# Layer-0 attention on eight Trainium2 cores: score matmuls on two row tiles, and softmax denominators carried by full transposes

## The chip, the cores and the metric

The kernel runs on the eight cores of one Trainium2 chip. All cores do the same work in layer 0 and each its own part of layer 1. The metric is the device time of one execution in microseconds (us), that of the slowest core; lower is better. The median of three runs of the kernel before is 497.73 us (496.81 to 498.98).

## The reference, cut to what matters

Two layers, each of attention plus a feed-forward branch on a layer norm of x [1, 1024, 256]. The change touches the attention of layer 0: 16 heads of 16 dimensions, causal, with rotary positions.

```python
Qr = _rope(Qh, cos, sin)                       # [heads, 1024, 16]
Kr = _rope(Kh, cos, sin)
scores = jnp.einsum('bhqd,bhkd->bhqk', Qr, Kr) * DH ** (-0.5)
scores = jnp.where(causal, jnp.finfo(scores.dtype).min, scores)
pattern = jax.nn.softmax(scores, axis=-1)
heads = jnp.einsum('bhqk,bhkd->bqhd', pattern, Vh).reshape(b, t, d)
return heads @ Wo.T
```

Everything else (the sign-weight feed-forward of layer 0, the attention of layer 1 with its two kinds of scores, the mixture of 32 experts) is computed as before.

## The kernel before, in words

`build` runs three blocks one after the other. `project_layer0` normalizes x, projects queries, keys and values, rotates the first two, splits them into a high and a low part (fp32r) and stores the parts to device memory (`q_stack`, `k_stack`). `attend_layer0` is the attention of layer 0. `layer1` is the rest. All cores run the first two blocks on all 1024 tokens.

A score is the product of three stacked parts (high times high, and the two cross terms, 3 x 16 rows) and two more rows that subtract the row's maximum: 50 rows of contraction per head. `load_pair` fetches a pair of heads by eight DMAs: head 0 to partitions 0 to 49, head 1 to partitions 64 to 113. The queries of both heads share one buffer; in the kernel before the keys of each head have a buffer of their own, whose other rows are zero, so that a matmul over all 128 partitions gives the scores of one head alone. The buffers are parts of `spare`, `xT_hi` and `xT_lo`, three sets in a ring (`NB` = 3): the load of pair n waits until the exponentials' scores of pair n-3 are done. The zeros are set once by GpSimd memsets, and `load_pair` waits for them through the semaphore `cleared`.

For each of the 8 pairs of heads TensorE does these steps, in an order that `attention_plan` writes out beforehand from a table of costs and due times; the order is a fixed list, and each engine follows its own:

- `max` (12 steps, line 839): queries by keys, two matmuls (one per head) of 128, 256, 384 or 512 columns into two banks; on a diagonal block two bf16 matmuls add the mask (line 821). VectorE reduces both banks to row maxima (line 774). Two slots of banks alternate.
- `shift`: the maxima are transposed (line 871), split by ScalarE and VectorE (lines 742 and 784) and written by four DMAs into the two last rows of the query stack (line 717).
- `exp` (9 steps, 11 blocks, line 892): keys by queries, again two matmuls per block and the mask on diagonal blocks; ScalarE takes the exponential into SBUF (line 755). Three banks rotate.
- `mix` (line 911, fp32): values by probabilities, for a group of four heads, each head on 32 columns of the array (128*32 in the profile). A head has 16 value columns and 16 columns of ones, so its 32 output rows are 16 rows of sums of values and 16 rows that all hold the denominator.
- Per group and half of the queries (8 times), a chain in bank 7: ScalarE copies the mixture out (line 763), `sum` brings one denominator row per head to the partitions of the queries by four fp32 matmuls against columns of the identity (line 921; two records each in the trace), VectorE inverts them (line 796), `spread` brings the inverse back to 32 rows per head by 16 fp32 matmuls of a broadcast column with the identity (line 931), and VectorE multiplies (line 801).

Up to the first `exp`, the matmuls of the feed-forward's second half (`down`, line 861) stand between the `max` steps. At the end four `join` steps project the heads (line 947).

Of the kernel before, what the change touches and what calls it, by code (L numbers as in the profile page):

```python
# [17 lines left out]
F32 = mybir.dt.float32  # L18
F32R = mybir.dt.float32r
# [6 lines left out]
P = 128  # L26
# [76 lines left out]
def build(nc, d):  # L103

    with ExitStack() as ctx:
        def sb(name, shape, dt=F32, on=ctx):
            return on.enter_context(nc.sbuf_tensor(name, shape, dt))

        ident = sb("ident", [P, P])
        ident_bf = sb("ident_bf", [P, P], BF16)  # L110
        mask_bf = sb("mask_bf", [P, P], BF16)

        xT_hi, xT_lo = sb("xT_hi", [P, KT, T], F32R), sb("xT_lo", [P, KT, T], F32R)
        acc = sb("acc", [P, KT, T])
        xn = acc[:].rearrange("p k t -> p (k t)").rearrange("p (j d) -> p j d", j=NT)

        bank = ctx.enter_context(nc.psum_tensor("bank", [P, 8, CH], F32))
        rope_scratch = {
            n: nc.dram_tensor(f"{n}_stack", (H0, MEMORY_ROWS, T), F32, kind="Internal").ap() for n in "qk"}

        early = {
            "wk_raw": sb("wk_raw", [P, KT * CH]),
            "xqT": sb("xqT", [P, KT, NQ]), "x_own": sb("x_own", [NQ, D]),
            "wk_in": ctx.enter_context(nc.semaphore("wk_in")),
            "pair_in": [ctx.enter_context(nc.semaphore(f"pair_in{n}")) for n in range(3)],
            "wo_in": ctx.enter_context(nc.semaphore("wo_in")),
        }

        x = sb("x", [P, NT, D])
        v_all = sb("v_all", [P, NT, H0, 2 * DH0])  # L130
        spare = sb("spare", [P, 5, T], F32R)

        q_buf = [spare[:, 0, :], xT_hi[:, 0, :], xT_hi[:, 1, :]]
        k_buf = [[spare[:, 1, :], spare[:, 2, :]], [xT_lo[:, 0, :], xT_lo[:, 1, :]], [spare[:, 3, :], spare[:, 4, :]]]
        early["wo"] = sb("wo", [P, NG, D])
        with ExitStack() as a:
            ffn = project_layer0(nc, d, a, sb, bank, x, acc, xT_hi, xT_lo, ident, ident_bf, mask_bf, v_all,
                                 spare, rope_scratch, q_buf, k_buf, early)
        heads = sb("heads", [P, NG, T])

        work = sb("work", [P, HSLOT0 * NE0 - 2, CH])
        joins = Joins(nc, ctx, sb)
        with ExitStack() as b:
            attend_layer0(nc, b, sb, bank, ident, ident_bf, mask_bf, v_all, rope_scratch, heads, q_buf, k_buf,
                          acc[:].rearrange("p k (c t) -> p (k c) t", c=NC), early["pair_in"], work, x, ffn, xT_hi,
                          xT_lo, d, early["wo"], joins, early)
        room = Room(work)
        l1 = Layer1(nc, ctx, room)
        with ExitStack() as e:
            layer1(nc, d, e, sb, bank, room, x, v_all, spare, heads, ident, mask_bf, xT_hi, xT_lo, xn, early, l1, joins)  # L150
# [82 lines left out]
def load_pair(sp, rope_scratch, pair, q, k, loaded):  # L233


    for h in range(2):
        for which, dst in (("q", q), ("k", k[h])):
            src, hi, top = rope_scratch[which][2 * pair + h], HI_ROW[which], h * STACK
            sp.dma_start(dst[top:top + DH0, :].bitcast(F32), src[hi:hi + DH0, :]).then_inc(loaded, 16)
            sp.dma_start(dst[top + DH0:top + STACK_ROWS, :].bitcast(F32), src).then_inc(loaded, 16)  # L240


def project_layer0(nc, d, ctx, sb, bank, x, room, xT_hi, xT_lo, ident, ident_bf, mask_bf, v_all, spare,
                   rope_scratch, q_buf, k_buf, early):


# [41 lines left out]
    v_projected, v_copied, v_cleared = sem("v_projected"), sem("v_copied"), sem("v_cleared")  # L288
    up_done, relu_done, hid_hi_done = sem("up_done"), sem("relu_done"), sem("hid_hi_done")
    hid_lo_done = [sem("hid_lo_by_pool"), sem("hid_lo_by_dve")]  # L290
    stored, cleared = sem("stored"), sem("cleared")

    STEPS = 3
    NU = NC * UT
# [2 lines left out]
    with nc.Block() as block:  # L297
        @block.sync
        def _(sp):
# [24 lines left out]
                             .bitcast(F32)).then_inc(stored, 16)  # L324

            sp.wait_ge(stored, STORES * 16)
            sp.wait_ge(cleared, 1)
            load_pair(sp, rope_scratch, 0, q_buf[0], k_buf[0], early["pair_in"][0])

        @block.scalar  # L330
# [96 lines left out]

        @block.gpsimd
        def _(pool):
            nc.gpsimd.memset(spare[:].bitcast(F32), 0.0).then_inc(cleared, 1)  # L430
            pool.wait_ge(w_hi_done, 1)
            nc.gpsimd.tensor_tensor(w_lo[:], w[:], w_hi[:].bitcast(F32), ALU.subtract).then_inc(w_lo_done, 1)
            pool.wait_ge(signs_done, 2)
            nc.gpsimd.memset(v_all[:], 1.0).then_inc(v_cleared, 1)
            for m in range(4):
                pool.wait_ge(rot_hi_done, m + 1)
                nc.gpsimd.tensor_tensor(part_lo[:, m, :], rot[m % 2][:], part_hi[:, m, :].bitcast(F32),
                                        ALU.subtract).then_inc(rot_lo_done, 1)
# [178 lines left out]
def attend_layer0(nc, ctx, sb, bank, ident, ident_bf, mask_bf, v_all, rope_scratch, heads, q_buf, k_buf,  # L617
# [29 lines left out]
    for n, unit in enumerate(EXP_UNITS):  # L647
# [8 lines left out]
    mixture = room[:, 0, :]  # L656
    probs_room = work
    probsT = [probs_room[:, n, :] for n in range(HSLOT * NE_ - 2)] + [room[:, 2, :], room[:, 3, :]]
    inv = buf("inv", [P, 2, TPC * GH])
    hid_hi, hid_lo, down_sign, down_scale, out_scale = ffn  # L660
    ffn_out, ffn_scaled = buf("ffn_out", [P, 2, D]), buf("ffn_scaled", [P, 2, D])

# [2 lines left out]
    shifted = [sem(f"shifted{n}") for n in range(2)]  # L665
    scored_T, exped, mixed = sem("scored_T"), sem("exped"), sem("mixed")
    mixture_out, summed, inverted, spread = (sem(n) for n in ("mixture_out", "summed", "inverted", "spread"))
    averaged = sem("averaged")
    cleared, down_done, down_copied, down_scaled, x_added = (
        sem(n) for n in ("cleared", "down_done", "down_copied", "down_scaled", "x_added"))  # L670

    MAX_FORMS = [(score_chunks(i)[c][1], score_chunks(i)[c][0] + score_chunks(i)[c][1] == (i + 1) * P)
                 for i, c in MAX_UNITS]
# [28 lines left out]
    with nc.Block() as block:  # L702
        @block.sync
        def _(sp):
            for pair in range(1, NB):

                sp.wait_ge(cleared, pair + 1)
                load_pair(sp, rope_scratch, pair, q_buf[pair], k_buf[pair], pair_in[pair])
            sp.dma_start(early["wk_raw"][:], d["w_k1"][0]).then_inc(early["wk_in"], 16)
            for p in range(NPR):  # L710
# [53 lines left out]

        @block.vector
        def _(dve):
            for name, at in DVE_STEPS:
                if name == "max":
                    p, n = at
# [22 lines left out]
                elif name == "invert":  # L792
                    e = at[0] * NC + at[1]

                    dve.wait_ge(summed, e + 1)
                    nc.vector.reciprocal(inv[:, e % 2, :], bank[:, O_BANK, 0:TPC * GH]).then_inc(inverted, 1)
                else:
                    g, c = at

# [4 lines left out]
        @block.gpsimd  # L804
        def _(pool):

            nc.gpsimd.memset(xT_hi[:, 0, :].bitcast(F32), 0.0).then_inc(cleared, 1)
            nc.gpsimd.memset(xT_lo[:].bitcast(F32), 0.0).then_inc(cleared, 1)
            nc.gpsimd.memset(xT_hi[:, 1, :].bitcast(F32), 0.0).then_inc(cleared, 1)
            for n in range(NT):  # L810
                pool.wait_ge(down_copied, n + 1)
                nc.gpsimd.tensor_tensor(ffn_scaled[:, n % 2, :], ffn_out[:, n % 2, :], down_scale[:], ALU.mult
# [3 lines left out]

        @block.tensor
        def _(pe):
            def masked(h, out, transposed, last):
                a, b = ident_bf[:], mask_bf[:]  # L820
                done = nc.tensor.matmul(out, *((b, a) if transposed else (a, b)), start=False, stop=True)  # L821
# [3 lines left out]
            for name, at in PE_STEPS:  # L825
                if name == "max":
# [9 lines left out]
                    diagonal = low + w == (i + 1) * P  # L836
                    for h in range(2):
                        out = bank[:, S_BANK + slot_of(p, n) + h, 0:w]
                        last = nc.tensor.matmul(out, q[:, i * P:(i + 1) * P], k[h][:, low:low + w], start=True,  # L839
                                                stop=not diagonal)  # L840
                    if diagonal:
                        for h in range(2):
# [31 lines left out]
                elif name == "exp":  # L874
# [8 lines left out]
                    for m, (j, c) in enumerate(EXP_UNITS[n]):  # L883
# [3 lines left out]
                        for h in range(2):  # L887
                            if m == 0 and t + h >= 3:

                                pe.wait_ge(exped, t + h - 2)  # L890
                            out = bank[:, E_BANK + (t + h) % 3, col:col + end - first]
                            last = nc.tensor.matmul(out, k[h][:, j * P:(j + 1) * P], q[:, first:end], start=True,  # L892
                                                    stop=not diagonal)
                            if final and not diagonal:
                                last.then_inc(scored_T, 1)
                        if diagonal:
# [19 lines left out]
                elif name == "sum":  # L916
# [1 line left out]
                    e = at[0] * NC + at[1]  # L918
                    pe.wait_ge(mixture_out, e + 1)
                    for b in range(TPC):  # L920
                        last = nc.tensor.matmul(bank[:, O_BANK, b * GH:(b + 1) * GH], mixture[:, b * P:(b + 1) * P],
                                                ident[:, DH0:P:2 * DH0], start=True, stop=True)
                    last.then_inc(summed, 1)
                else:

                    e = at[0] * NC + at[1]
                    pe.wait_ge(inverted, e + 1)
                    for b in range(TPC):
                        for h in range(GH):
                            wide = inv[:, e % 2, b * GH + h:b * GH + h + 1].to_broadcast([P, 2 * DH0])  # L930
                            last = nc.tensor.matmul(bank[32 * h:32 * h + 32, O_BANK, b * P:(b + 1) * P], wide, ident[:],
                                                    start=True, stop=True)
                    last.then_inc(spread, 1)


# [1003 lines left out]
```

## Time and profile before

| what | value |
|---|---|
| median of 3 runs | 497.73 us (496.81 to 498.98) |
| profiled execution, slowest core (core 2) | span 513.9 us |
| spans of the eight cores in it | 488.1 to 513.9 us |
| core 7 of it, read throughout below | span 493.6 us, mean granted clock 0.948 |
| busy, page of core 2 | TensorE 446.4 us (87%), VectorE 296.6 us (58%), ScalarE 188.7 us (37%), GpSimd 77.6 us (15%) |

Of the profiled execution no time but its spans is shown. Cores 2 and 3 of it ran at a mean granted clock of 0.90 and took some 513 us, the six others 488 to 495 us at 0.94 to 0.955. How to read it: `attend_layer0` lies between 68 and 273 us of core 7's span. Times are us from the start of that core's span. A row of the timeline gives start, length, engine, line, operation, tiles, tile of the array (128*128 or 128*32), shape and count. The length of a matmul row reaches to the modelled end of its last matmul, so that rows of TensorE overlap; what a step costs in a dense stretch is the distance from its start to the start of the next row.

### The profile page before, as it was taken

Reading aid. Unit: us, or ns where it says so; the run is one execution under the profiler, and the core shown is the slowest. Engines: PE = TensorE matmul, PEld = TensorE weight load, DVE = VectorE, ACT = ScalarE, POOL = GpSimd, SP = SyncE. Lnnn points to the kernel's source line nnn. Section 1 sums busy time; section 2 is a strip of 40 time slices with the busy share of each in tenths; the row PEclk is TensorE's granted clock in tenths of the full one; section 3 lists DMA queues with packets and bytes.
Section 4 is the critical chain, followed back from the end, with each engine's and each line's share of the span. In section 5 each row is a group of like instructions: output and inputs, shape, how many; then the busy total and the mean of one; then the engine's idle time right before and its main releaser. Section 6 shows DMA issues by size and latency. Waiting matters only on the chain. (4 is left out here: it accounts for less than half of the span.)

```text
span 513.9 us, 6696 instructions; the slowest of 8 cores (488.1 to 513.9 us)
## 1 busy us (share of the span) xinstructions
PE 446.4 (87%) x2576; PEld 311.9 (61%) x2576; DVE 296.6 (58%) x550; ACT 188.7 (37%) x339; POOL 77.6 (15%) x58
## 2 busy tenths in 40 slices
PE   1479669689799999999997928889999999999997
PEld 1369458566556556555565826557777677667764
DVE  4679956277366566463118799977653852412332
ACT  1435501256345555546612621532324314312111
POOL 3245654300000000000001143212101100000000
PEclk9999969889899899899999969878888888888999
DMA  7716322101011021000007812031211111400263
GB/s 206 264 41 200 134 58 94 39 0 56 21 55 45 24 62 35 38 0 3 1 1 244 262 41 84 1 123 32 72 42 41 41 42 41 155 0 0 76 212 122
DMA packets 13022, 38.63 MB, mean 75 GB/s; under 512 B 2656, under 2 KB 4576, under 8 KB 12704
## 3 DMA queue, kind: packets, MB, share of 16 engines
q1 hardware_dynamic: 12992, 38.22, 23.9%
q8 instruction: 20, 0.33, 0.3%
q14 instruction: 10, 0.08, 0.1%
HBM read 33.62 MB, written 4.59 MB: 74 GB/s over the span
## 5 line engine op out<-in xcount | busy, mean ns | idle before, releaser
L774 DVE TENSOR_REDUCE b_maxes<-bank 128x2 f32<-128x1024 f32 (+2 forms) x96 | 89.6, 956 | 53.1 <-PE bank L839 27.5
L755 ACT ACTIVATE work<-bank 128x512 f32<-128x512 f32 x140 | 76.3, 596 | 77.6 <-PE bank L821 54.6
L1709 PE MATMUL bank<-xT_hi,spare 128*128 128x512 f32 x128 | 47.0, 437 | 9.9 <-DVE work L1553 9.4
L911 PE MATMUL bank<-work,v_all 128*32 128x512 f32 (+3 forms) x372 | 39.0, 497 | 0.1
L1709 PEld LDWEIGHTS bank<-xT_hi,spare 128*128 128x128 f32 x128 | 27.2, 213 | 16.5 <-issue 10.2
L1670 POOL TENSOR_TENSOR spare<-wk_raw,spare 128x1024 fp32r<-128x1024 f32 x4 | 9.6, 2395 | 181.1 <-ACT spare L1424 181.1
L1460 ACT COPY heads<-bank 128x512 f32<-128x512 f32 x16 | 9.4, 584 | 60.2 <-PE bank L1787 60.1
L839 PE MATMUL bank<-spare 128*128 128x512 f32 (+3 forms) x72 | 21.1, 384 | 10.7 <-DMA spare<-k_stack 10.7
L1802 PE MATMUL bank<-heads,acc 128*128 128x512 f32 (+3 forms) x64 | 29.0, 605 | 0.0
L1617 DVE CUSTOM_DVE_ANT_0 work<-bank,work 128x1024 f32<-128x1024 f32 x16 | 19.6, 1222 | 15.0 <-PE bank L1778 11.8
L1743 PE MATMUL bank<-work,xqT 128*128 128x384 f32 (+1 forms) x80 | 27.8, 494 | 0.0
L1709 PE MATMUL bank<-xT_lo,spare 128*128 128x512 f32 x64 | 27.2, 426 | 0.0
L892 PE MATMUL bank<-spare 128*128 128x512 f32 (+3 forms) x72 | 23.0, 410 | 4.7 <-DMA spare<-b_shift_lo 4.7
L1787 PEld LDWEIGHTS bank<-ident,work 128*128 128x128 f32 x128 | 17.7, 158 | 12.5 <-issue 9.3
L1681 POOL TENSOR_TENSOR x<-work 128x512 f32<-128x512 f32 x8 | 10.2, 1275 | 96.1 <-DVE work L1552 78.3
L1778 PE MATMUL bank<-v_all,work 128*128 128x512 f32 x32 | 19.1, 728 | 4.7 <-DVE work L1617 2.6
L892 PE MATMUL bank<-xT_hi,xT_lo 128*128 128x512 f32 (+3 forms) x72 | 22.1, 396 | 0.4 <-ACT work L755 0.4
L839 PE MATMUL bank<-xT_lo,xT_hi 128*128 128x512 f32 (+3 forms) x72 | 21.4, 395 | 1.1 <-DMA xT_lo<-k_stack 0.8
L1787 PE MATMUL bank<-ident,work 128*128 128x128 f32 x128 | 20.1, 309 | 2.4 <-DVEq L1598 2.4
L1452 ACT ACTIVATE work<-work 128x1024 f32<-128x1024 f32 x16 | 18.4, 1149 | 9.0 <-DVE work L1617 9.0
L839 PEld LDWEIGHTS bank<-spare 128*128 128x128 f32 x72 | 12.3, 205 | 14.6 <-DMA spare<-k_stack 11.3
L1743 PEld LDWEIGHTS bank<-work,xqT 128*128 128x128 f32 x80 | 15.9, 204 | 8.2 <-issue 2.8
(196 smaller groups left out, 894.2 us busy)
## 6 DMA issues: line engine op xcount, KB each, us to landing
work<-in_gu SPq DMA_DIRECT2D x8, 768.0 KB, 5.1
work<-in_down SPq DMA_DIRECT2D x8, 384.0 KB, 3.3
wk_raw<-in_w_k SPq DMA_DIRECT2D x4, 512.0 KB, 8.6
work<-in_w_q SPq DMA_DIRECT2D x4, 512.0 KB, 7.7
work<-in_w_v SPq DMA_DIRECT2D x4, 512.0 KB, 3.6
work<-in_w_o SPq DMA_DIRECT2D x4, 512.0 KB, 3.7
spare<-k_stack SPq DMA_DIRECT2D x10, 136.0 KB
xT_hi<-q_stack SPq DMA_DIRECT2D x10, 136.0 KB
```

Of the source, the lines that this page charges most:

```text
L755: nc.scalar.activation(probs(head, n), bank[:, E_BANK + t % 3, :], ACT.Exp, scale=SCALE0).then_inc(exped, 1)
L774: nc.vector.tensor_reduce(maxes[:, p % 2, c, :, i], bank[:, first:first + 2, 0:w], AX_X, ALU.max, negate=True).then_inc(maxed, 1)
L839: last = nc.tensor.matmul(out, q[:, i * P:(i + 1) * P], k[h][:, low:low + w], start=True, stop=not diagonal)
L892: last = nc.tensor.matmul(out, k[h][:, j * P:(j + 1) * P], q[:, first:end], start=True, stop=not diagonal)
L911: last = nc.tensor.matmul(bank[32 * h:32 * h + 32, O_BANK, first - c * CH:end - c * CH], v_all[:, j, g * GH + h, :], src, start=(j == 0), ...
L1452: nc.scalar.activation(probs[:, h % NPROBS, :], probs[:, h % NPROBS, :], ACT.Exp, scale=-1.0, bias=neg_max[:, h:h + 1], accum_out=row_sum[ ...
L1617: nc.vector.tensor_tensor_reduce(probs[:, h % NPROBS, :], bank[:, S_BANK:S_BANK + NC, :] .rearrange("p b t -> p (b t)"), mask, -1.0, 3.0e3 ...
L1709: last = nc.tensor.matmul(place(step, part), a[:, k, rows], b[:, k, cols], start=(k == 0 and n == 0), stop=(k == KT - 1 and n == 2))
L1743: last = nc.tensor.matmul(place(step, part)[:, 0:w], xqT[:, k, :], l1.gu[:, m % 2, at:at + w], start=(k == 0), stop=(k == KT - 1))
L1778: last = nc.tensor.matmul(bank[:, S_BANK + c, :], q[:, h, :], keys[g % 2][:, i, c * CH:(c + 1) * CH], start=True, stop=True)
L1787: last = nc.tensor.transpose(place(step)[:, b * NQ:(b + 1) * NQ], probs[:, h % NPROBS, j * P:(j + 1) * P], ident[:])
L1802: last = nc.tensor.matmul(view[:, :, j * QPB:NQ], xn[:, j, k * P:(k + 1) * P], src, start=(j == 0), stop=(j == NT - 1))
```

## The change

Two things. First, the two score matmuls of a step contract over rows 0 to 49 and rows 64 to 113 alone, so the built program places them on two tiles of 64 x 128 of the array instead of one of 128 x 128; the keys of both heads then share one buffer, no zeros are needed, and the four memsets and the wait for them go. Second, `sum` transposes the whole mixture (four transposes of 128 x 128), the reciprocal reads the column of each head, a new VectorE copy spreads each inverse over 16 columns of a zeroed tile `inv_wide` (zeros where the rows of ones are), and `spread` transposes that back (four transposes in place of 16 matmuls).

```diff
-        spare = sb("spare", [P, 5, T], F32R)
+        spare = sb("spare", [P, 4, T], F32R)
...
-        k_buf = [[spare[:, 1, :], spare[:, 2, :]], [xT_lo[:, 0, :], xT_lo[:, 1, :]], [spare[:, 3, :], spare[:, 4, :]]]
+        k_buf = [spare[:, 1, :], xT_lo[:, 0, :], xT_lo[:, 1, :]]
...
-        for which, dst in (("q", q), ("k", k[h])):
+        for which, dst in (("q", q), ("k", k)):
...
-            sp.wait_ge(cleared, 1)
             load_pair(sp, rope_scratch, 0, q_buf[0], k_buf[0], early["pair_in"][0])
...
-            nc.gpsimd.memset(spare[:].bitcast(F32), 0.0).then_inc(cleared, 1)
...
-                sp.wait_ge(cleared, pair + 1)
                 load_pair(sp, rope_scratch, pair, q_buf[pair], k_buf[pair], pair_in[pair])
...
+            nc.vector.memset(inv_wide[:], 0.0)
...
-                    nc.vector.reciprocal(inv[:, e % 2, :], bank[:, O_BANK, 0:TPC * GH]).then_inc(inverted, 1)
+                    nc.vector.reciprocal(inv[:, e % 2, :], bank[:, O_BANK, DH0::2 * DH0]).then_inc(inverted, 1)
+                    dve.wait_ge(inverted, e + 1)
+                    wide = inv_wide[:].rearrange("q (n r) -> q n r", r=2 * DH0)[:, :, 0:DH0]
+                    nc.vector.tensor_copy(wide, inv[:, e % 2, :].unsqueeze(2).to_broadcast([P, TPC * GH, DH0])
+                                          ).then_inc(widened, 1)
...
-            nc.gpsimd.memset(xT_hi[:, 0, :].bitcast(F32), 0.0).then_inc(cleared, 1)
-            nc.gpsimd.memset(xT_lo[:].bitcast(F32), 0.0).then_inc(cleared, 1)
-            nc.gpsimd.memset(xT_hi[:, 1, :].bitcast(F32), 0.0).then_inc(cleared, 1)
...
+            def rows(h):
+                return slice(h * STACK, h * STACK + STACK_ROWS)
...
-                        last = nc.tensor.matmul(out, q[:, i * P:(i + 1) * P], k[h][:, low:low + w], start=True,
+                        last = nc.tensor.matmul(out, q[rows(h), i * P:(i + 1) * P], k[rows(h), low:low + w], start=True,
                                                 stop=not diagonal)
...
-                            last = nc.tensor.matmul(out, k[h][:, j * P:(j + 1) * P], q[:, first:end], start=True,
-                                                    stop=not diagonal)
+                            last = nc.tensor.matmul(out, k[rows(h), j * P:(j + 1) * P], q[rows(h), first:end],
+                                                    start=True, stop=not diagonal)
...
-                        last = nc.tensor.matmul(bank[:, O_BANK, b * GH:(b + 1) * GH], mixture[:, b * P:(b + 1) * P],
-                                                ident[:, DH0:P:2 * DH0], start=True, stop=True)
+                        last = nc.tensor.transpose(bank[:, O_BANK, b * P:(b + 1) * P], mixture[:, b * P:(b + 1) * P],
+                                                   ident[:])
...
-                        for h in range(GH):
-                            wide = inv[:, e % 2, b * GH + h:b * GH + h + 1].to_broadcast([P, 2 * DH0])
-                            last = nc.tensor.matmul(bank[32 * h:32 * h + 32, O_BANK, b * P:(b + 1) * P], wide, ident[:],
-                                                    start=True, stop=True)
+                        last = nc.tensor.transpose(bank[:, O_BANK, b * P:(b + 1) * P],
+                                                   inv_wide[:, b * P:(b + 1) * P], ident[:])
```

The steps of TensorE stand in the same order in both programs; what a step holds changes. TensorE around the `sum` and the `spread` of one group, before (L839 and L892 are the scores, L821 the masks, L921 the `sum`, L931 the `spread`):

```order
L892 MATMUL bank<-xT_hi,xT_lo 128x128 x2
L821 MATMUL bank<-ident_bf,mask_bf 128x128 x2
L921 MATMUL bank<-ident,acc 128x4 x4
L839 MATMUL bank<-spare 128x128 x2
L821 MATMUL bank<-mask_bf,ident_bf 128x128 x2
L892 MATMUL bank<-xT_hi,spare 128x512 x2
L821 MATMUL bank<-ident_bf,mask_bf 128x128 x2
L931 MATMUL bank<-ident,b_inv 32x128 x16
L839 MATMUL bank<-spare 128x512 x2
```

The same place of the change (scores L840 and L893, masks L822, `sum` L922, `spread` L930):

```order
L893 MATMUL bank<-xT_hi,xT_lo 128x128 x2
L822 MATMUL bank<-ident_bf,mask_bf 128x128 x2
L922 MATMUL bank<-ident,acc 128x128 x4
L840 MATMUL bank<-spare 128x128 x2
L822 MATMUL bank<-mask_bf,ident_bf 128x128 x2
L893 MATMUL bank<-xT_hi,xT_lo 128x512 x2
L822 MATMUL bank<-ident_bf,mask_bf 128x128 x2
L930 MATMUL bank<-ident,b_inv_wide 128x128 x4
L840 MATMUL bank<-spare 128x512 x2
```

No step has moved; the `spread` is 4 instructions instead of 16, and it is now of the full array's tile. The rows don't show the tile of a score pair: in the built program it is 64 x 128, at rows 0 and 64, for all 384 score matmuls, and stays 128 x 128 for masks, `sum` and `spread` and 128 x 32 for `mix`. Between steps in this order the tile changes 94 times before (47 times to 128 x 32 and 47 times back) and 337 times after.

VectorE at an inversion, in the change (L771 the maxima, L793 the reciprocal, L796 the new copy, L802 the product):

```order
L781 TENSOR_TENSOR b_shift_lo<-bank,b_shift_hi 16x128
L771 TENSOR_REDUCE b_maxes<-bank 128x2
L793 RECIPROCAL b_inv<-bank 128x16
L796 COPY b_inv_wide<-b_inv 128x16x16
L771 TENSOR_REDUCE b_maxes<-bank 128x2
L802 TENSOR_TENSOR heads<-acc,bank 128x512
```

Before, the same rows stand there without the copy; a maximum still stands between the inversion and the product. GpSimd at the start of `attend_layer0`, before (the three memsets, then the feed-forward's scaling and sum):

```order
L804 UNCONDITIONAL_BRANCH
L807 MEMSET xT_hi 128x1024
L808 MEMSET xT_lo 128x2048
L809 MEMSET xT_hi 128x1024
L812 TENSOR_TENSOR b_ffn_scaled<-b_ffn_out,a_downs 128x256
```

In the change the first row is followed by the last at once, and SyncE's loads of pairs 1 and 2 stand first in its block with no wait ahead of them.

## Rows read from the trace of the kernel before

**Rows 1.** Cores of the profiled execution: span and mean granted TensorE clock.

```profile
core 7: 493.6 us, clock 0.948
```

**Rows 2.** Windows of core 7: length, busy (count) of PE, PEld, DVE, ACT, POOL; PEclk; DMA share; GB/s.

```profile
173.10:179.90 6.80, 6.80 (x52) 5.11 (x51) 1.93 (x4) 2.17 (x4) 0.00 (x0) 0.50 0.01 2
...
110.00:255.00 145.00, 137.24 (x1143) 81.95 (x1143) 77.99 (x102) 76.15 (x146) 0.00 (x0) 0.95 0.11 30
68.00:94.80 26.80, 26.07 (x185) 23.74 (x185) 15.05 (x18) 3.59 (x8) 13.57 (x17) 0.89 0.25 76
```

**Rows 3.** Waits of core 7, 55 to 275 us: us in total, times, longest.

```profile
ACT work L755 <- PE bank L821: 55.9, 39, 4.4
...
PE bank L839 <- DMA spare<-k_stack: 12.4, 3, 7.7
PEld bank L892 <- ACT work L755: 12.3, 18, 0.8
...
PE bank L892 <- DMA spare<-b_shift_lo: 4.8, 1, 4.8
```

**Rows 4.** Timeline of PE, core 7, a dense stretch at full clock.

```profile
204.63 0.73 PE L839 MATMUL bank<-spare 128*128 128x512 f32 x2
205.19 0.51 PE L892 MATMUL bank<-xT_hi,spare 128*128 128x384 f32 x2
205.55 0.28 PE L821 MATMUL bank<-ident_bf,mask_bf 128*128 128x128 bf16 x2
205.64 0.42 PE L892 MATMUL bank<-xT_hi,spare 128*128 128x128 f32 x2
205.90 0.29 PE L821 MATMUL bank<-ident_bf,mask_bf 128*128 128x128 bf16 x2
206.00 0.48 PE L839 MATMUL bank<-spare 128*128 128x256 f32 x2
206.32 0.29 PE L821 MATMUL bank<-mask_bf,ident_bf 128*128 128x128 bf16 x2
206.54 1.06 PE L911 MATMUL bank<-work,v_all 128*32 128x512 f32 x8
207.53 0.72 PE L839 MATMUL bank<-spare 128*128 128x512 f32 x2
```

**Rows 5.** The same timeline: a pair of 512 columns that follows another.

```profile
192.30 0.62 PE L892 MATMUL bank<-xT_hi,xT_lo 128*128 128x512 f32 x2
192.76 0.62 PE L839 MATMUL bank<-spare,xT_hi 128*128 128x512 f32 x2
```

**Rows 6.** The same timeline: the sum and the spread of one group.

```profile
201.63 1.01 PE L921 MATMUL bank<-ident,acc 128*128 128x4 f32 x8
202.50 0.42 PE L839 MATMUL bank<-spare 128*128 128x128 f32 x2
...
203.62 1.08 PE L931 MATMUL bank<-ident,b_inv 128*32 128x128 f32 x32
```

**Rows 7.** The same timeline, layer 1: eight fp32 transposes of 128 x 128.

```profile
329.95 1.23 PE L1787 MATMUL bank<-ident,work 128*128 128x128 f32 x8
330.94 0.48 PE L1709 MATMUL bank<-xT_hi,spare 128*128 128x512 f32 x1
```

**Rows 8.** Timeline of core 7: first memset, first load of pair 1, first exponentials' scores.

```profile
67.69 0.95 POOL L807 MEMSET xT_hi<- 128x1024 f32 x1 [0.83 <-POOLq L297]
...
70.41 0.31 SPq L239 DMA_DIRECT2D xT_hi<-q_stack  x1
...
99.65 1.19 PE L892 MATMUL bank<-spare 128*128 128x512 f32 x2 [4.80 <-DMA spare<-b_shift_lo]
```

**Rows 9.** The same timeline: first DMA of pair 3's load, and its first score pair.

```profile
116.67 0.33 SPq L239 DMA_DIRECT2D spare<-q_stack  x1
...
130.78 0.44 PE L839 MATMUL bank<-spare 128*128 128x128 f32 x2 [3.31 <-DMA spare<-k_stack]
```

**Rows 10.** Groups of core 7, 60 to 275 us: the reciprocal (busy, mean ns, idle before).

```profile
L796 DVE RECIPROCAL b_inv<-bank 128x16 f32<-128x16 f32 x8 | 2.0, 256 | 12.7 <-PE bank L921 12.7
```

More of the change, by code:

```diff
@@ L137, in build @@
             ffn = project_layer0(nc, d, a, sb, bank, x, acc, xT_hi, xT_lo, ident, ident_bf, mask_bf, v_all,
-                                 spare, rope_scratch, q_buf, k_buf, early)
+                                 rope_scratch, q_buf, k_buf, early)
         heads = sb("heads", [P, NG, T])
@@ L240, in load_pair, with project_layer0 @@
             sp.dma_start(dst[top + DH0:top + STACK_ROWS, :].bitcast(F32), src).then_inc(loaded, 16)
-def project_layer0(nc, d, ctx, sb, bank, x, room, xT_hi, xT_lo, ident, ident_bf, mask_bf, v_all, spare,
+def project_layer0(nc, d, ctx, sb, bank, x, room, xT_hi, xT_lo, ident, ident_bf, mask_bf, v_all,
                    rope_scratch, q_buf, k_buf, early):
@@ L290, in project_layer0 @@
     hid_lo_done = [sem("hid_lo_by_pool"), sem("hid_lo_by_dve")]
-    stored, cleared = sem("stored"), sem("cleared")
+    stored = sem("stored")
     STEPS = 3
@@ L658, in attend_layer0 @@
     probsT = [probs_room[:, n, :] for n in range(HSLOT * NE_ - 2)] + [room[:, 2, :], room[:, 3, :]]
-    inv = buf("inv", [P, 2, TPC * GH])
+    inv, inv_wide = buf("inv", [P, 2, TPC * GH]), buf("inv_wide", [P, CH])
     hid_hi, hid_lo, down_sign, down_scale, out_scale = ffn
@@ L667, in attend_layer0 @@
     mixture_out, summed, inverted, spread = (sem(n) for n in ("mixture_out", "summed", "inverted", "spread"))
-    averaged = sem("averaged")
-    cleared, down_done, down_copied, down_scaled, x_added = (
-        sem(n) for n in ("cleared", "down_done", "down_copied", "down_scaled", "x_added"))
+    averaged, widened = sem("averaged"), sem("widened")
+    down_done, down_copied, down_scaled, x_added = (
+        sem(n) for n in ("down_done", "down_copied", "down_scaled", "x_added"))
     MAX_FORMS = [(score_chunks(i)[c][1], score_chunks(i)[c][0] + score_chunks(i)[c][1] == (i + 1) * P)
@@ L926, in _ @@
                     e = at[0] * NC + at[1]
-                    pe.wait_ge(inverted, e + 1)
+                    pe.wait_ge(widened, e + 1)
                     for b in range(TPC):
-                        for h in range(GH):
-                            wide = inv[:, e % 2, b * GH + h:b * GH + h + 1].to_broadcast([P, 2 * DH0])
-                            last = nc.tensor.matmul(bank[32 * h:32 * h + 32, O_BANK, b * P:(b + 1) * P], wide, ident[:],
-                                                    start=True, stop=True)
+                        last = nc.tensor.transpose(bank[:, O_BANK, b * P:(b + 1) * P],
+                                                   inv_wide[:, b * P:(b + 1) * P], ident[:])
                     last.then_inc(spread, 1)
```

## The prediction

> **What bounds the kernel now.** I read the spans of the cores first, then windows, waits and the timeline of one core. The durations come from core 7, span 493.6 us [rows 1]; cores 2 and 3 had a lower granted clock for the same program. The median of the runs, 497.73 us, lies 4.1 us above core 7's span, which holds the slower cores and what lies outside a span; I take that difference as fixed.
>
> Only 68 to 273 us can change. From 110 to 255 us TensorE (PE) is busy 137.2 of 145 us, VectorE 78.0, ScalarE 76.2 [rows 2], and ScalarE's exponentials spend 55.9 us waiting for PE's masks [rows 3]: the attention is bound by PE's dense order of steps. PE itself waits in few places: 4.8 us for the shift of pair 0 at 94.8 to 99.65 us, and 12.4 us for loads of keys, of which 7.7 are before the block's start [rows 3]. So I price the steps by the distance from start to start in a dense stretch.
>
> **Score pairs, the gain.** Today the two heads stream one after the other. A pair with its mask takes at 128 columns 0.26 + 0.10 us (205.64, 205.90, 206.00), at 256 columns 0.32 us to its mask (206.00 to 206.32) [rows 4]; 128 columns more add 0.107 us at full clock. With 0.10 for the mask: 0.36, 0.42, 0.53 and 0.64 us for 128 to 512 columns. A pair of 512 without mask takes 0.46 us behind another pair [rows 5] and 0.56 behind a tile change (204.63 to 205.19) [rows 4]; I take 0.53. Per pair of heads there are 24 score pairs: 16 with mask, four of each width, and 8 of 512 columns without.
>
> On two row tiles both heads stream at once: half of that time. The trace has no row tile. The nearest rows are the column tiles of `mix`: eight records of 512 columns (two passes of four heads) take 0.99 us (206.54 to 207.53) [rows 4], where 8 x 512 columns in a row at the 0.107 us per 128 would take 3.4, so tiles side by side do stream together here. The bounds for a pair are half the streams and all of them.
>
> **Tile changes, the cost.** A mask is followed by a score pair after 0.10 us (205.90 to 206.00), but by `mix`, on another tile, after 0.22 us (206.32 to 206.54) [rows 4]: 0.12 us for the change; since part of the weight load now lies behind it I take 0.10 from the end of the streams. The order has 94 changes before and 337 after, 243 more, because each masked score pair now stands between two. Behind a change the first weight load is bare, 0.11 us (eight loads of the `sum` take 0.87 us, 201.63 to 202.50 [rows 6]). A masked pair becomes 0.11 + N columns at full rate + 0.10 + 0.11 (masks) + 0.10, which is 0.47, 0.53, 0.58 and 0.63 us: up by 0.11, 0.11, 0.05, and down by 0.01. Four of each: +1.0 us per pair of heads, +8.3 us for eight. A plain pair becomes 0.11 + 0.21 = 0.32 us: -0.21 each, 64 of them, -13.4 us. For 24 masks that are followed by `mix` the exit was already paid: -2.9 us. Sum of the scores: -8.0 us. So most of what the streams save, the changes take. The bounds: a change of a row tile could cost nothing (+0 instead of 243 x 0.10 = 24.3 us), or the second tile's weights could load behind the first's, 0.11 us at each of 154 changes into a row tile, +17 us. I take the column tile's price, the only tile change in the trace.
>
> That is also what the Trainium skill states (TensorEngine Tiling (Array Packing), Key Properties): changing the tiling mode, not just the tile, drains the engine, while tiles load weights and stream independently. By it the sum above stands as it is. [Rows 4] agree for the column tile, with 0.12 us; no row here shows a row tile.
>
> **Denominators.** `sum` takes 0.87 us and `spread` 1.01 us (203.62 to 204.63) [rows 4, 6]. Eight fp32 transposes take 0.99 us in layer 1 [rows 7], so four take 0.50. Saved: 0.37 + 0.51, and 0.12 for the change into the 32-column tile: 1.0 us, eight times, -8.0. Where a transpose step stands between score pairs it brings its own two changes; for about half of the 16 steps that is +1.6. Sum -6.4 us. The new copy on VectorE (256 elements per partition) is not in the trace; the nearest row is the reciprocal of 16 elements, 0.26 us [rows 10]. I take 0.3 us, and bound it by that and by 0.6. It lengthens the chain in bank 7, whose cover is the other steps of PE, and costs nothing as long as PE has them; at the last group it is bare, +0.3, against 1.0 saved there. The memset of `inv_wide` runs in VectorE's idle time before the first scores.
>
> PE's work therefore shrinks by 8.0 + 6.4 = 14.4 us.
>
> **What the waits take back.** The load of pair 3 starts at 116.67 us, when the exponentials' scores of pair 0 are done, and PE starts pair 3 at 130.78 after 3.31 us of idleness [rows 9]: 14.1 us from issue to use, by a queue that the change leaves as it is, over 10.8 us of PE's work. PE's work from 99.6 to 254.8 shrinks by 14.4 of 155, 9%, so this cover shrinks by 1.0 us, and the same for pairs 4 to 7; two of the five have a little slack today. I take +4.5. The short waits for ScalarE (12.3 us at 18 weight loads, hidden so far under a running matmul [rows 3]) and the shifts, where PE runs out of other steps, grow too: I take +3, 0.4 us per pair of heads; the bounds are 0 and 8, the whole gain of a denominator. Net of waits: -6.9 us.
>
> **The start.** Pair 1's load now waits for the first memsets: they begin at 67.69 us, the first DMA goes at 70.41 [rows 8]. Without them it goes 2.7 us earlier, and with it the whole queue of pairs 1 and 2 and of a layer-1 weight, behind which the shift of pair 0 lands at 99.65. PE is at that wait from 94.8 on and has 4.8 us to spare, so the score pairs before it change nothing, and the wait ends 2.7 us earlier (bounds 0 and 2.7): -2.7. The memset of `spare` is long over when needed.
>
> **The clock.** After PE's waits the granted clock drops to 0.50, for example from 173.1 to 179.9 us, with PE busy all of the 6.8 us [rows 2]: such a stretch of 3.4 us loses 1.7 us of work. The waits for pairs 3, 5 and 7 grow, and pairs 4 and 6 get one, and at half clock the tile changes fill more of the time. I take three more stretches of 3.4 us, +5.1; bounds 0 and, as a rival, much more.
>
> **Sum.** -6.9 - 2.7 + 5.1 = **-4.5 us**: core 7's span goes to 489.1, and with the 4.1 us above it the time to **493.2 us**, 0.9% faster. What a measurement of this kernel can tell from no change is about 0.5%, 2.5 us.
>
> **Rivals.**
> - *A change of row tile is nearly free.* A masked pair of 512 columns takes 0.64 us today for 0.53 us of streams, so some of a drain may hide in what is lost there already. PE's work falls by up to 24 us more, but then the fixed 14.1 us of the loads [rows 9] and VectorE bind, and half or more is lost: about 482 us. Against: 0.12 us at the column tile.
> - *The gain is eaten by waits and clock.* The short waits take their upper bound, 8 instead of 3 us: 498.2 us.
> - *Slower: weights of the two tiles load one after the other.* Place: the first score pair behind each of 154 changes; price 0.11 us, +17 us on PE. It decides from about 0.04 us on. With more work PE waits less for loads, so some 6 us come back: 493.2 + 17 - 6 = 504 us. For it: full-width fp32 weight loads stand 0.11 us apart in the `sum` [rows 6]. Against: the four column tiles.
> - *The clock stays down.* If PE, with shorter streams between its changes, stays at the lower level for 30 us more, it loses 15 us: 508 us, and more if longer.
> - *No overlap of the streams at all*, so that the change doesn't do what it says: the scores gain nothing and pay 24.3 us of changes, less 2.9 and 6.4: +15, and less wait at the loads: some 508 us.
>
> The Trainium skill (TensorE: Matmul & The Clock Gate, What overlaps and what doesn't) states that weight loads overlap running matmuls when the row group differs. By that the forecast holds, not the serial rival; no row of this case shows it.
>
> **Chances.** Forecast 0.35 (0.32 faster, 0.03 same); free changes 0.16, faster; eaten gain 0.17 (0.15 same, 0.02 faster); serial weights 0.17 (0.15 slower, 0.02 same); clock 0.10 and no overlap 0.05, slower. Together faster 0.50, same 0.20, slower 0.30. The range goes from 484 us, near the free changes, to 507 us, over the serial case; the forecast's own range is 489 to 496.
>
> **What would show it.** Score rows with tile 64*128 whose two starts lie within 0.02 us of each other: right; 0.1 or 0.2 apart: serial weights or streams. A mask that starts 0.42 us after a 512-column pair behind a change, and 0.20 us from mask start to the next score: the price of a change. `sum` and `spread` at 0.5 us. The first exponentials' scores near 97 us instead of 99.65. Waits for the loads of pairs 3 to 7 of 1 to 4.5 us each. Windows at 0.50: more than now by about three. A time above 500 us would mean that I have the wrong price for a change or the wrong clock.

## The result and the profile after

The change takes **513.62 us** (median of 4 runs, 512.38 to 515.27), the kernel before beside it 497.89 us (496.81 to 498.98): a ratio of 1.032, 95% interval 1.029 to 1.035. It is slower by 16 us, where 4.5 us less were forecast, and it lies above the range of 484 to 507 us. The forecast was wrong in sign. In some executions, of the kernel before too, a pair of cores ran at a lower clock than the others; these are left out below, and where none was left the spans of the other cores are given.

Cores of the profiled execution of the change (515.27 us), span and mean granted clock:

```profile
core 0: 507.6 us, clock 0.869
...
core 3: 492.5 us, clock 0.900
core 4: 513.5 us, clock 0.860
...
core 7: 508.0 us, clock 0.872
```

Before, core 7 had a clock of 0.948 [rows 1]. Now no core is above 0.900, and the core with the highest clock has the shortest span. Windows of core 4 (columns as in [rows 2]; the seventh figure is the granted clock):

```profile
68.00:94.80 26.80, 26.20 (x151) 20.82 (x151) 12.80 (x16) 3.09 (x7) 8.19 (x12) 0.75 0.28 81
110.00:255.00 145.00, 137.74 (x776) 57.23 (x774) 72.64 (x97) 60.47 (x117) 0.00 (x0) 0.66 0.09 30
```

From 110 to 255 us PE is busy as long as before (137.7 us, before 137.2), with 776 matmul records instead of 1143, and the clock is 0.66 instead of 0.95 [rows 2]. The reader should not take "busy" for "at work": the same busy time holds far less of it. Cut at the points where the clock changes, core 4 shows this:

```profile
105.30:163.30 58.00, 57.12 (x258) 23.19 (x256) 29.26 (x37) 23.30 (x45) 0.00 (x0) 0.50 0.10 30
163.40:183.70 20.30, 17.66 (x152) 8.53 (x148) 12.82 (x18) 12.07 (x24) 0.00 (x0) 1.00 0.14 42
183.80:204.20 20.40, 20.15 (x90) 8.37 (x90) 7.92 (x11) 5.43 (x10) 0.00 (x0) 0.50 0.12 39
204.30:231.50 27.20, 23.73 (x195) 10.89 (x194) 18.01 (x26) 15.37 (x30) 0.00 (x0) 1.00 0.10 35
231.60:258.80 27.20, 27.20 (x118) 9.44 (x116) 10.57 (x12) 8.68 (x16) 0.00 (x0) 0.50 0.00 1
258.90:291.50 32.60, 30.36 (x232) 15.96 (x231) 7.15 (x17) 15.72 (x30) 0.00 (x0) 1.00 0.01 2
```

Three stretches at 0.50 (1.2 GHz), 58.0, 20.4 and 27.2 us long, 105.6 us together. The kernel before has four on core 7 in the same part of the program, and they are short, 6.7, 3.3, 6.8 [rows 2] and 3.3 us:

```profile
98.10:104.80 6.70, 5.15 (x20) 4.07 (x21) 1.56 (x2) 1.70 (x4) 0.00 (x0) 0.50 0.00 2
...
132.20:135.50 3.30, 3.30 (x22) 2.27 (x26) 0.95 (x2) 1.63 (x4) 0.00 (x0) 0.50 0.00 0
...
217.50:220.80 3.30, 3.30 (x39) 2.55 (x38) 1.06 (x3) 0.94 (x2) 0.00 (x0) 0.50 0.02 5
```

The later falls stand at the same places in both kernels, behind waits for loads: at 183.8 us within a wait of 2.50 us for keys that ends at 184.05, and at 231.6 us behind one of 3.06 us that ends at 230.91. The first is another matter. Before, the clock fell at 98.1 us, inside the wait of 4.8 us for the shift. In the change that wait is gone, and between 94 and 105.3 us PE waits once, for 0.56 us, and then works through masked pairs, and the clock falls all the same. What is new, then, is that the clock can fall without a long wait, and above all that it doesn't come back, although PE is busy for 57.12 of the 58.0 us. What the lower level costs is in the timeline of PE, core 4. At half clock:

```profile
115.27 0.79 PE L840 MATMUL bank<-xT_lo,xT_hi 50*128 50x512 f32 x2
116.00 0.40 PE L822 MATMUL bank<-mask_bf,ident_bf 128*128 128x128 bf16 x2
116.33 0.79 PE L840 MATMUL bank<-xT_lo,xT_hi 50*128 50x512 f32 x2
```

and at full clock:

```profile
100.08 0.49 PE L893 MATMUL bank<-spare 50*128 50x512 f32 x2 [0.56 <-ACT b_ffn_out L731]
100.50 0.29 PE L822 MATMUL bank<-ident_bf,mask_bf 128*128 128x128 bf16 x2
100.72 0.50 PE L840 MATMUL bank<-xT_lo,xT_hi 50*128 50x512 f32 x2
...
217.50 0.28 PE L822 MATMUL bank<-ident_bf,mask_bf 128*128 128x128 bf16 x2
217.62 0.61 PE L930 MATMUL bank<-ident,b_inv_wide 128*128 128x128 f32 x4
218.16 0.50 PE L840 MATMUL bank<-spare 50*128 50x512 f32 x2
218.50 0.36 PE L893 MATMUL bank<-xT_hi,xT_lo 50*128 50x384 f32 x2
218.79 0.29 PE L822 MATMUL bank<-ident_bf,mask_bf 128*128 128x128 bf16 x2
219.01 0.33 PE L893 MATMUL bank<-xT_hi,xT_lo 50*128 50x128 f32 x2
219.27 0.29 PE L822 MATMUL bank<-ident_bf,mask_bf 128*128 128x128 bf16 x2
219.49 0.39 PE L840 MATMUL bank<-spare 50*128 50x256 f32 x2
```

A masked pair of 512 columns takes 0.64 us at full clock (100.08 to 100.72) and 1.06 at half (115.27 to 116.33). So a microsecond at the lower level does 0.60 of the work of masked pairs and loses 0.40; a `mix` of 512 columns takes 1.86 us (123.17 to 125.03) where it takes 0.99 at full clock, and loses 0.47. The lower level lasts 105.6 us instead of 20.1, 85.5 us more: 34 us lost as an estimate, 40 if all the work were like `mix`. That is more than the whole result, and with the lower figure the sum nearly closes: -14.4 (the work that the prediction takes from PE) + 34.2 + 1.7 (PE's idle time from 110 us to the last `spread`: 9.5 of 181.5 us, before 7.8 of 159.7) - 0.9 (first shift behind the start at 110.96 instead of 111.86 us) = +20.6 us. Measured from core 7 before to core 4 now: 513.5 - 493.6 = +19.9.

PE's waits on core 4, as in [rows 3]:

```profile
PE bank L840 <- DMA spare<-k_stack: 7.6, 1, 7.6
PE bank L840 <- DMA xT_lo<-k_stack: 5.6, 2, 3.1
...
PE bank L893 <- DMA xT_hi<-b_shift_lo: 0.7, 1, 0.7
```

The 7.6 us are before the block. Inside it the loads of keys cost 5.6 us in two waits. Before, they cost the same in three (3.31, 1.36 and 0.92 us, the last for a buffer that [rows 3] doesn't list). The 4.8 us for the shift of pair 0 are gone.

### The profile page after: what moved, and what is told of

The parts are those of the page before. It is cut to its first block and busy times, and to the rows that moved or that the text cites. A ratio compares the mean times of both kernels' runs of the same rounds, so it can differ in the third digit from the quotient of the medians.

```text
span 513.5 us, 6188 instructions; the slowest of 8 cores (492.5 to 513.5 us)
## 1 busy us (share of the span) xinstructions
PE 449.5 (88%) x2320; PEld 278.7 (54%) x2320; DVE 299.1 (58%) x559; ACT 188.1 (37%) x339; POOL 69.5 (14%) x54
## 5 line engine op out<-in xcount | busy, mean ns | idle before, releaser
L771 DVE TENSOR_REDUCE b_maxes<-bank 128x2 f32<-128x1024 f32 (+2 forms) x96 | 89.9, 956 | 79.5 <-PE bank L822 40.9
L1708 PE MATMUL bank<-xT_hi,spare 128*128 128x512 f32 x128 | 44.6, 417 | 9.6 <-DVE work L1552 9.0
L912 PE MATMUL bank<-work,v_all 128*32 128x512 f32 (+3 forms) x372 | 52.5, 647 | 0.4 <-DVE heads L802 0.4
L840 PE MATMUL bank<-xT_lo,xT_hi 50*128 50x512 f32 (+3 forms) x120 | 31.4, 540 | 5.6 <-DMA xT_lo<-k_stack 5.6
L893 PE MATMUL bank<-xT_hi,xT_lo 50*128 50x512 f32 (+3 forms) x120 | 32.7, 530 | 1.0 <-DMA xT_hi<-b_shift_lo 0.7
L893 PEld LDWEIGHTS bank<-xT_hi,xT_lo 50*128 50x128 f32 x120 | 14.5, 229 | 26.4 <-issue 17.9
L1742 PE MATMUL bank<-work,xqT 128*128 128x384 f32 (+1 forms) x80 | 25.7, 465 | 0.0
L840 PEld LDWEIGHTS bank<-xT_lo,xT_hi 50*128 50x128 f32 x120 | 14.5, 248 | 19.6 <-DVE b_maxes L771 6.2
L840 PE MATMUL bank<-spare 50*128 50x512 f32 (+3 forms) x72 | 18.6, 529 | 7.6 <-DMA spare<-k_stack 7.6
L1801 PE MATMUL bank<-heads,acc 128*128 128x512 f32 (+3 forms) x64 | 24.0, 517 | 0.0
L822 PE MATMUL bank<-mask_bf,ident_bf 128*128 128x128 bf16 x128 | 22.2, 268 | 0.0
L893 PE MATMUL bank<-spare 50*128 50x512 f32 (+3 forms) x72 | 21.3, 543 | 0.7 <-ACT b_ffn_out L731 0.6
```

The costliest lines, as they stand in the source:

```text
L771: nc.vector.tensor_reduce(maxes[:, p % 2, c, :, i], bank[:, first:first + 2, 0:w], AX_X, ALU.max, negate=True).then_inc(maxed, 1)
L840: last = nc.tensor.matmul(out, q[rows(h), i * P:(i + 1) * P], k[rows(h), low:low + w], start=True, stop=not diagonal)
L893: last = nc.tensor.matmul(out, k[rows(h), j * P:(j + 1) * P], q[rows(h), first:end], start=True, stop=not diagonal)
L912: last = nc.tensor.matmul(bank[32 * h:32 * h + 32, O_BANK, first - c * CH:end - c * CH], v_all[:, j, g * GH + h, :], src, start=(j == 0), ...
L1708: last = nc.tensor.matmul(place(step, part), a[:, k, rows], b[:, k, cols], start=(k == 0 and n == 0), stop=(k == KT - 1 and n == 2))
L1742: last = nc.tensor.matmul(place(step, part)[:, 0:w], xqT[:, k, :], l1.gu[:, m % 2, at:at + w], start=(k == 0), stop=(k == KT - 1))
```

## The experiments

Three theories. **A:** the score pairs stream side by side, the streams get sparse, and the clock, once down, stays down. **A2:** the idle moments at the tile changes alone do that. **B, D:** the transposes, or the price of the tile changes as such, and the clock only goes along. The kernel before took 496.97 us on the chip of the first four kernels (one execution).

**Row tiles alone** (old `sum` and `spread`):

```diff
-                        last = nc.tensor.transpose(bank[:, O_BANK, b * P:(b + 1) * P], mixture[:, b * P:(b + 1) * P],
-                                                   ident[:])
+                        last = nc.tensor.matmul(bank[:, O_BANK, b * GH:(b + 1) * GH], mixture[:, b * P:(b + 1) * P],
+                                                ident[:, DH0:P:2 * DH0], start=True, stop=True)
```

and likewise for the `spread`, the reciprocal's columns and the copy.

> The change with the old sum and spread of the denominators (layer 0's scores alone on row tiles; 344 tile changes on TensorE, 94 in the kernel before, 337 in the change). Theory A, the granted clock stays down in layer 0 once the score pairs stream side by side: the loss stays and the denominators' 6.4 us come back on top, 514 to 524 us, mean granted clock of the cores 0.85 to 0.89 as in the change (0.945 in the kernel before). Rival B, the full transposes of the sum and the spread are what costs: 494 to 501 us, clock at 0.93 or more.

Measured: 524.2 and 525.91 us, clocks 0.837 to 0.879 in the profiled execution, which took 525.91. The loss is with the row tiles; without the new denominators it is 11 us larger, where 6.4 were forecast, and the time lies just above the forecast's 524.

**Transposes alone** (the kernel before with the new `sum`, `spread` and copy):

> The kernel before with the new sum and spread alone (scores on the full array with zero-padded keys; 88 tile changes). Theory A: the eight sums and spreads give 8 x (0.33 + 0.47) = 6.4 us, of which the waits for loads may take back up to 3, clock untouched at 0.94 to 0.95: 491 to 496 us, faster than the kernel before. Rival B, the transposes are what costs: 505 us or more. Rival C, the gain is taken back whole by waits: 497 to 499 us.

Measured: 489.9, 490.67 and 493.77 us, in the profiled execution (490.67) at clocks of 0.941 to 0.961: 7.1 us below the kernel before for the best of each, 6.3 for the middle one, just below the range for the best two. Windows of core 7, the slowest of the profiled execution:

```profile
110.00:200.00 90.00, 82.35 (x590) 50.24 (x591) 55.20 (x76) 46.34 (x89) 0.00 (x0) 0.94 0.14 39
200.00:270.00 70.00, 63.16 (x440) 36.33 (x440) 27.96 (x49) 32.81 (x63) 0.00 (x0) 0.95 0.04 12
```

The denominators' half of the change is a gain as it was worked out, and the clock stays at 0.94. B in the form of the transposes is out.

**Masks on the row tiles.** Each head's mask product, 128 rows deep, is split into two of 64 rows, one after the other on the head's own tile; the other halves of identity and mask are loaded once to swapped partitions:

```diff
-                done = nc.tensor.matmul(out, *((b, a) if transposed else (a, b)), start=False, stop=True)
+                for part in range(2):
+                    for h in range(2):
+                        half = slice(h * STACK, (h + 1) * STACK)
+                        a, b = (ident_bf[half, :], mask_bf[half, :]) if part == 0 else (other[half, 0, :], other[half, 1, :])
+                        done = nc.tensor.matmul(outs[h], *((b, a) if transposed else (a, b)), start=False, stop=part == 1)
```

> The change, with each head's mask product split into two halves of 64 rows, so that masks run on the same two row tiles as the scores and need no tile change (148 tile changes where the change has 337). Rival D, the tile changes' own price is what costs: 189 x 0.10 us = 19 us less than the change, 490 to 497 us, and the clock back at 0.93 or more. Theory A: the streams are as sparse as before the edit, the clock stays down (0.85 to 0.89), and only the changes' own price goes, stretched by the lower clock less where PE then waits for ScalarE and loads: 495 to 508 us.

Measured: spans of 475.2 to 483.6 us for the other six cores of the profiled execution, at clocks of 0.901 to 0.918. Its time comes from a second occasion:

> The same kernel as the one with masks on the row tiles, for an interval. Its undisturbed cores had spans of 475 to 484 us where the kernel before had 488 to 494: 484 to 488 us, ratio to the kernel before 0.97 to 0.985, clock 0.90 to 0.92. If its gain was of that one chip: 494 us or more.

Measured: **484.13 us**, the kernel before 497.56: ratio 0.975, 95% interval 0.972 to 0.977. It beats both kernels. Its timeline of PE on core 1, at full clock:

```profile
232.34 0.45 PE L902 MATMUL bank<-spare 50*128 50x384 f32 x2
232.62 0.24 PE L832 MATMUL bank<-ident_bf,mask_bf 64*128 64x128 bf16 x2
232.69 0.23 PE L832 MATMUL bank<-other_half 64*128 64x128 bf16 x2
232.72 0.31 PE L902 MATMUL bank<-spare 50*128 50x128 f32 x2
232.87 0.24 PE L832 MATMUL bank<-ident_bf,mask_bf 64*128 64x128 bf16 x2
```

The masked pair of 384 columns takes 0.38 us (232.34 to 232.72), in the change 0.51 behind a plain pair (218.50 to 219.01) and 0.59 between two masks. In the records the four widths come to 0.43, 0.36, 0.30 and 0.24 us, where the change has 0.645, 0.59, 0.53 and 0.475: 0.23 less each. A pair between two masks has lost two tile changes, so one costs 0.115 us; a pair whose mask is followed by `mix` has lost one, and takes 0.11 us less. For 189 changes less that is 22 us at full clock. And its windows (core 1, the slowest):

```profile
110.00:200.00 90.00, 83.23 (x790) 43.99 (x790) 58.51 (x79) 47.51 (x93) 0.00 (x0) 0.80 0.15 44
200.00:270.00 70.00, 60.01 (x478) 32.61 (x475) 30.95 (x61) 31.86 (x60) 2.34 (x1) 0.89 0.10 30
```

The time falls by 29.5 us against the change, more than either theory said, and the clock is still 0.80 and 0.89 where D asked for 0.93. So neither stands alone: the changes cost their own price, and the clock is low even with 148 changes, though less so. On core 1 the stretches at 0.50 between 104 and 221 us are of 20.3, 6.8, 13.5 and 13.6 us, 54.2 us together where core 4 of the change has 105.6, which by the 0.40 above is worth another 20 us (an estimate). The waits take part of the two gains back: PE is idle for 13.6 us from 110 to 258.8 us, in the change for 9.5 from 110 to 291.5.

**The kernel before with split masks.** The same split in the kernel before: 332 tile changes, full-array scores that stream one after the other.

> The kernel before (scores on the full array) with its mask products on row tiles: 332 tile changes as in the change, with the score streams as long as before and still one behind the other. Theory A in its narrow form, that it is the side-by-side streams which bring the clock down: 238 more changes x 0.10 us = 24 us less some 5 of waits hidden, 512 to 522 us, with the clock at 0.93 or more. Theory A2, the pauses at the changes alone bring it down: clock 0.85 to 0.90 and 525 us or more. Rival E, a change behind a full-array score is hidden by the stream ahead of it: 498 to 504 us.

Measured: 507.61 us (one execution), clocks 0.963 to 0.969. Windows of core 1 of the profiled execution, which is another one (clock of that core 0.956):

```profile
110.00:200.00 90.00, 87.50 (x733) 48.39 (x732) 49.21 (x63) 41.58 (x80) 0.00 (x0) 0.96 0.13 38
200.00:270.00 70.00, 69.28 (x639) 36.88 (x637) 30.25 (x41) 35.29 (x67) 0.00 (x0) 1.00 0.05 14
```

As many changes as in the change, and the clock is higher than in the kernel before. A2 is out. The time is 10.6 us above the kernel before, less than forecast. A masked pair of 512 columns takes 0.88 us in its records against 0.65, so 0.23 for two changes, the price found above. For 238 changes that is 27 us. What comes off is in the trace: on core 1 PE waits 1.6 us for loads and not at all for the shift, where core 7 of the kernel before waits 5.6 and 4.8 us, and the clock is at 0.50 for 6.8 us of the block instead of 20.1, worth some 5 us by the 0.40. So fewer falls go along with fewer waits here: the experiment excludes A2, but doesn't separate longer streams from missing waits.

**Every score pair streamed twice.** The direct test of A: the change with more to do.

```diff
-                    for h in range(2):
+                    times = 2
+                    for turn, h in enumerate(tuple(range(2)) * times):
```

> The change with every score pair issued twice into the same bank, 192 pairs and 384 matmuls more, the second pass writing what the first wrote; 337 tile changes as in the change, nothing else altered. At the full clock the second passes are 64 x 0.215 us for the plain pairs and 128 x about 0.135 us for the masked ones (the extra 128 columns per pair at 0.054 us each, mean 2.5 pieces) = 31 us of added streams. Theory A (the clock fell because the streams grew sparse): the clock is back at 0.94 to 0.97, as in the kernel before with split masks, and the time is that kernel's 507.6 less the denominators' 6.4, about 501 us, 496 to 506: below the change's 513.6 with 31 us of work more. Rival: the low clock has another cause (the tile changes, the two tiles at once): the clock stays below 0.90, and the time rises to 535 us or more.

Measured: 510.17 and 515.03 us, ratio to the kernel before 1.041, interval 1.036 to 1.047. Windows of core 7, the slowest (508.4 us, clock 0.936), cut where the clock rises:

```profile
110.60:141.10 30.50, 30.50 (x157) 15.58 (x155) 11.63 (x14) 9.27 (x17) 0.00 (x0) 0.50 0.11 28
141.30:279.00 137.70, 135.73 (x1125) 69.47 (x1128) 68.72 (x96) 66.72 (x128) 0.00 (x0) 1.00 0.09 26
```

With 31 us of streams more at full clock the time is some 4 us above that of the change (ratios 1.041 and 1.032), and the mean clock of the cores 0.955 instead of 0.877: one long stretch at 0.50, and then 137.7 us without any. Two more executions, of 518.97 and 523.36 us, are not in the ratio; in the first no core is below a clock of 0.927, so the ratio may be somewhat low. The rival wanted 535 us and a clock below 0.90. The number of tile changes, their places and the two tiles at once are those of the change, so it was the amount of work that PE has between the changes which let the clock stay up or not. It does so in two ways. The falls are fewer, because PE waits less: 1.4 us for loads on core 7 in the block, where the change has 5.6. And the stretches are shorter: the only one that a core has in the block lasts 13.7 us on four cores and 30.7 us on three (one has none), where the first one of the change lasts 27.3 to 58.0 us. The second pass adds weight loads along with streams, and no run separates the two. The time is 4 to 9 us above the 496 to 506 forecast: I had left out that the first stretch would remain. The mean over cores from the second to the third shift is 23.3 us here and 18.2 in the kernel with split masks.

**Masks on the tiles, plain pairs twice**, to see if this can pay:

> Masks on the row tiles (148 tile changes) with the 64 plain score pairs alone issued twice: 64 x 0.215 = 13.8 us of streams added at the full clock. Theory A: the clock rises from 0.91 to 0.93 to 0.96 on undisturbed cores, which pays for most of the added work: the time is within 5 us of masks on the tiles alone, 482 to 492 us. Rival, no effect on the clock: 14 us or more on top, 496 us or more.

Measured: 489.46 us, ratio 0.986 (0.983 to 0.989), clocks 0.919 to 0.940. From core 1 of the version without doubling to core 2 here, the slowest of each, the clock rises from 0.80 to 0.87 (110 to 200 us) and from 0.89 to 0.93 (200 to 270 us):

```profile
110.00:200.00 90.00, 81.35 (x803) 44.39 (x803) 54.55 (x75) 45.88 (x89) 0.00 (x0) 0.87 0.16 39
200.00:270.00 70.00, 63.05 (x557) 34.53 (x554) 29.47 (x54) 33.42 (x63) 0.98 (x1) 0.93 0.08 22
```

8.5 of the 13.8 us come back: on core 2 the stretches at 0.50 in the block are of 13.5, 10.1 and 10.0 us, 34 us together instead of 54; the one near 104 us is missing. But the time is 5.3 us above the version without doubling. Work added to hold the clock is not worth its price here.

## Why the prediction was wrong

- **Row tiles stream together: right.** A pair of 512 columns has its mask 0.42 us after its start behind a change (100.08 to 100.50), as written. In the records the two heads' starts lie 1 to 4 ns apart in most pairs, so serial weights and "no overlap" are out.
- **Price of a change, 0.10 us: right in the change's order.** Masked pairs of 512 to 128 columns take 0.645, 0.59, 0.53 and 0.475 us between masks, forecast 0.63, 0.58, 0.53 and 0.47. A plain pair takes 0.34 (218.16 to 218.50), forecast 0.32. The Trainium skill's rule (TensorEngine Tiling (Array Packing), Key Properties), a drain at a changed mode and independent tiles otherwise, agrees with both. From the kernel before, whose four masked widths come to 1.95 us together against 2.24 now, masked pairs cost 32 x 0.29 = +9.3 (forecast +8.3), the plain ones give 64 x 0.227 = -14.5 (-13.4), and the masks in front of `mix` take 0.22 us as before, -2.8 (-2.9): -8.0 us, as forecast. Removing changes gave nearly the same price, 0.115 us for one.
- **Denominators, -6.4: right**, shown by the transposes alone with -6.3 to -7.1. `spread` takes 0.54 us (217.62 to 218.16), the copy 0.29 us.
- **Waits given back, +7.5: too much on this core.** PE's idle time in the block grew by 1.7 us, the loads' part not at all (5.6 us in both): at half clock PE arrives later at each load. With the clock up less was hidden: in the version with masks on the tiles PE waits 9.1 us for loads of keys on core 1.
- **The start, -2.7: the wait went, the 2.7 us only on some cores.** The exponentials' first scores start at 97.33 us on core 0, near 97 as forecast, but at 100.08 on core 4. There 68 to 94.8 us ran at 0.75 instead of 0.89, so PE arrived too late to have 4.8 us to spare. "The score pairs before it change nothing" was a statement at full clock. The mean of the first shift behind it moved by 2.4 us, from 111.5 to 109.1.
- **The clock, +5.1: this step failed.** "I take three more stretches of 3.4 us": their number did not grow, from four to three, but their length did, by 85.5 us together, and the loss was some 34 us where 5.1 were taken. The rival "the clock stays down" had the mechanism and the sign, but with "30 us more", 508 us and a chance of 0.10; its length was too small. The error in the argument was to take the length of a stretch from the kernel before (6.8 us in [rows 2]) as a property of the chip, though the change was to halve the streams that follow each fall. The Trainium skill (TensorE: Matmul & The Clock Gate, What's actually happening) says that the clock is set by how busy PE has been recently. Read with the profile's busy share it does not tell the two kernels apart: PE was busy for 57.12 of 58.0 us and the clock stayed at 0.50, so here the measurement decides.
- Of the other rivals, the eaten gain is out with the waits. "A change of row tile is nearly free" is out at 0.10 to 0.12 us.

What stays open: why a stretch ends when it does. Core 3 came out of its first after 27.3 us, core 4 after 58.0, in the same program, and the span of core 3 itself was 492.5, 501.2, 508.6 and 505.2 us in the four executions of the change. It also stays open whether the streams or the weight loads that come with them hold the clock. And it wasn't tried whether another order of the steps, with plain pairs or `mix` behind the waits for loads, would bring the clock back sooner.

## What to carry to other kernels

Where half of the array streams in half of the time, ask what the clock will do before counting the microseconds saved: compare stretches at 0.50 for their length, not only their number, and give a chance to each fall lasting. Price a packed step with its neighbours, since a tile change in and out of it cost 0.10 to 0.12 us each and ate three quarters of what the scores' streams saved; what pays is to bring the neighbours onto the same tiles, which turned 513.6 us into 484.1. And a change in two parts is best tried in two: one half gained 6 to 7 us alone, the other lost 28.

## What the runs showed of the hardware

- A busy PE at a clock of 0.50 for 58.0 us on end, with 57.12 us of it busy, and a kernel with 31 us more to stream that takes only some 4 us more, 510.17 and 515.03 us, ratios to the kernel before 1.041 beside 1.032.
- The mean granted clock doesn't follow the number of changes by itself, but how much work PE has between them: 0.966 with 332 changes and serial full-array scores, 0.955 with 337 and pairs streamed twice, 0.877 with 337 and pairs streamed once. With the same score streams, fewer changes raise it: 0.916 with 148 instead of 337, and 0.93 with plain pairs twice besides.
- The clock fell at 105.3 us on core 4 of the change with no wait above 0.56 us between 94 and 105.3 us.
- A tile change costs 0.115 us at full clock: 0.23 us for two, both where they were taken away (0.645 to 0.43 us for a masked pair of 512 columns) and where they were added (0.65 to 0.88).
- Two halves of 64 rows on two tiles, at 0.10 us for four mask products in a row (232.62 to 232.72), cost no more than two products of 128 rows on the full array (0.10, [rows 4]).
